# A decoder layer on one core: attention values in 32-column tiles, turned as they are made, with smaller decay, gate and rotation products

**Profile.** How to read it: one execution, slowest core, us unless ns; L and a number is a source line. 1 busy time by engine, 2 the same in 40 slices (tenths; PEclk the granted TensorE clock), 3 DMA queues, 4 the chain that set the end, 5 groups by cost and what they waited for, 6 DMA issues and landing times.

```text
span 1482.9 us, 38226 instructions
## 1 busy us (share of the span) xinstructions
PE 1395.5 (94%) x15843; PEld 923.7 (62%) x15868; DVE 1182.2 (80%) x3196; ACT 832.5 (56%) x1599; POOL 219.3 (15%) x221
## 2 busy tenths in 40 slices
PE   6988999999999999999999999999999988899999
PEld 4655666655766566655766566655766557756765
DVE  6557889987898879987897888987898868965663
...
DMA packets 20212, 31.27 MB, mean 21 GB/s; under 512 B 1480, under 2 KB 17864, under 8 KB 19784
## 3 DMA queue, kind: packets, MB, share of 16 engines
...
## 4 chain that ended last, share of the span: by engine, by line
PE 78%; DVE 14%; ACT 5%; issue 2%; DMA 0%; another core or an unknown queue 0%; POOL 0%; SPq 0%; ACTq 0%; DVEq 0%
PE bank L2141 15%; PE bank L1818 7%; PE bank L2079 6%; PE bank L1688 6%; PE four L1909 4%; PE bank L2064 4%; PE bank L2042 4%; PE bank L1713 3%; PE bank L1821 3%; PE four L1953 3%; PE bank L1738 2%; PE four L1713 2%; PE bank L1720 2%; PE four L1959 2%; PE bank L1694 1%
## 5 line engine op out<-in xcount | busy, mean ns | idle before, releaser
L2141 PE MATMUL bank<-w_sb,cs 128*128 128x512 f32 x512 | 245.6, 598 | 1.0 <-ACT qkv L1031 0.2
L738 POOL TENSOR_TENSOR decayed<-state,pk 128x512 f32<-128x512 f32 x64 | 79.4, 1240 | 801.0 <-DVE state L1416 801.0
L2141 PEld LDWEIGHTS bank<-w_sb,cs 128*128 128x128 f32 x512 | 93.8, 190 | 91.0 <-issue 82.7
L1031 ACT ACTIVATE cs<-bank 128x512 f32<-128x512 f32 x112 | 66.7, 595 | 148.1 <-PE bank L1694 79.5
L2079 PEld LDWEIGHTS bank<-vx_sb,cs 128*128 128x128 f32 x896 | 108.9, 189 | 24.2 <-ACT cs L981 17.0
L2079 PE MATMUL bank<-vx_sb,cs 128*128 128x136 f32 x896 | 118.4, 283 | 3.9 <-ACT cs L981 1.9
L1818 PE MATMUL bank<-hT,w_sb 128*128 128x512 f32 (+1 forms) x224 | 110.0, 614 | 3.3 <-DVE rotb L1261 0.8
L981 ACT COPY cs<-bank 128x512 f32<-128x512 f32 x114 | 66.4, 582 | 72.8 <-PE bank L2064 72.8
L1275 DVE SCALAR_TENSOR_TENSOR qkv<-pre,l_sb,qkv 128x512 f32<-128x512 f32 x144 | 99.3, 745 | 0.0
L1628 DVE SCALAR_TENSOR_TENSOR cs<-cs,rwt 128x256 f32<-128x256 f32 x196 | 85.3, 492 | 15.5 <-ACT cs L1031 15.2
L973 ACT ACTIVATE cs<-cs 128x1024 f32<-128x1024 f32 x60 | 63.3, 1055 | 40.2 <-DVE cs L1506 40.2
...
## 6 DMA issues: line engine op xcount, KB each, us to landing
...
```

What stands on the lines that cost most here:

```text
L738: fin("dec", tt(decayed[:, :, :, :], state[:, :, :, :], eGC[:, c, :].unsqueeze(1).unsqueeze(3).to_broadcast([P, 4, G * B, DH]), ALU.mult))
L2141: mm(dst, x1T[:, k, b * TB:b * TB + TB], ew[:, k, ep * 512:ep * 512 + 512], start=k == 0, stop=False)
```

**Timings so far.**

| | before |
|---|---|
| Profiled span | 1482.9 us |
| TensorE matmul busy (PE) | 1395.5 us, 94% |
| Weight load (PEld) | 923.7 us, 62% |
| VectorE (DVE) | 1182.2 us, 80% |
| ScalarE (ACT) | 832.5 us, 56% |
| GpSimd (POOL) | 219.3 us, 15% |
| Chain that ended last | PE 78%, DVE 14%, ACT 5%, issue 2% |
| Mean granted TensorE clock | 0.994 |
| 120 to 600 us (480 us) | PE 459.80, DVE 410.87, ACT 284.22 us busy |
| 960 to 1320 us (360 us) | PE 338.44, DVE 296.72, ACT 207.80 us busy |

**Task.**

```python
# per batch b, head h (16 of them, 16 channels each), half f: 1024 queries, 64 keys
p[f]  = softmax(q[f] @ k[f].T * 8 ** -0.5)
o     = p[0] @ v - lam * (p[1] @ v)
o     = o * rsqrt(mean(o * o over the head's 16 channels) + 1e-5) * subln_w
x     = x + o.reshape(tokens, 256) @ Wp + bp
```

```python
p2     = (hidden @ cond_in_W) as pairs (re, im)
states = scan(state = rotate(state, theta) + p2)        # 64 rotations
cond   = rmsnorm(states); deltas = cond @ delta_W       # q, k, v, beta
beta   = sigmoid(ctrl_beta + delta_beta); g = sigmoid(ctrl_decay)
# in chunks of 16 tokens: sums of log g within the chunk, and over the whole chunk
```

**Patch.** The values product now has the probabilities moving and the values stationary. The probabilities are stored half by half, so that a transposed block of 128 rows is two heads of one half. For each unit there are 16 products, each with 128 rows, 32 stationary columns and 128 moving columns, four of them in the four 32-column groups of the array. `vpair` holds two heads' values for the product, `opair` ones for the row sums, so that sums and values come in the same shape with channels on the partitions. ScalarE makes the reciprocal of the sums by Ln and Exp (`den`), VectorE multiplies and subtracts, and the head norm sums over 16 channels by a product with the block matrix `bones` (`asum`), so that `turn3` is gone. The decay sums within a chunk and over it are read from the product that already made the row sums (`grow`), and the two products of `decay` are gone. The 32 gate columns are made as four 128-token blocks in four column groups (`db`), which makes one transpose of the four in `btr`. The second half of the rotation input and of its inverse come by DMA of the two halves of the partitions (`swap`) and not from products (`rot.1`, `unrot`). The orders, the wait counts and the number of identity products in KEEP are set anew for all engines.

```diff
@@ -115,217 +115,214 @@
     "steady": {
         "pe": steps('''
-        decay +gate.1 sum.2 grow -turn2.0 sum.3 -turn2.1 -qx.0.0 -qx.0.1 +cond -sc.0.0 -qx.1.0 -qx.1.1 -sc.0.1 vturn
-        raw.0 raw.1 -sc.1.0 -sc.1.1 -pt.0 raw.2 -pt.1 raw.3 -pv.0.0 -pv.0.1 raw.4 raw.5 -sc.2.0 -sc.2.1 -pt.2 raw.6
-        raw.7 -pt.3 +db -pv.1.0 -pv.1.1 -sc.3.0 -sc.3.1 -pt.4 +proj.0.0 -pt.5 +proj.0.1 -pv.2.0 -pv.2.1 +btr -sc.4.0
...
+        grow sum.2 +gate.1 -turn2.0 -qx.0.0 sum.3 -qx.0.1 +cond -turn2.1 vturn -sc.0.0 -qx.1.0 -sc.0.1 -qx.1.1 raw.0
+        raw.1 -sc.1.0 -sc.1.1 -pt.0 raw.2 -pt.1 raw.3 -pv.0 raw.4 raw.5 -sc.2.0 -sc.2.1 -pt.2 raw.6 raw.7 -pt.3 -pv.1
+        -sc.3.0 +db -sc.3.1 -pt.4 +proj.0.0 -pt.5 +proj.0.1 -pv.2 -sc.4.0 +btr d1.0 +brep.0 -pt.6 -sc.4.1 -pt.7
...
-        ax = cs[:, 5, :].rearrange("p (b h v) -> p b h v", b=B, h=H)
-        at2 = cs[:, 6, :]
-        ta = cs[:, 7, 0:256].rearrange("p (n v) -> p n v", v=DH)
+        axT = channels(5)
+        arsT = channels(6)
+        ta, den = [cs[:, 7, 2 * TB * n:2 * TB * n + 2 * TB].rearrange("p (f t) -> p f t", f=2) for n in range(2)]
         ye = cs[:, 4:6, :].rearrange("p s (r n) -> p (s r) n", r=2)
         comb = tokens(6)
         ot = tokens(6)
         gT = cs[:, 7, T:2 * T]
...
+            def swap(dst, src, event_):
+                for n in range(2):
+                    sp.dma_start(dst[64 * n:64 * n + 64, :], src[64 - 64 * n:128 - 64 * n, :]).then_inc(event_.sem, 16)
+            def rotated(i):
+                if i == 0:
+                    sp.wait_ge(su["angles"], 1)
+                sp.wait_ge(ev["p_sb"].sem, ev["p_sb"].at(i))
+                swap(rotb, swapped, p_in)
+                sp.wait_ge(ev["y"].sem, ev["y"].at(i))
+                swap(swapped, rota, y_in)
...
+                def rot():
+                    up("rot_ps")
+                    if i:
+                        act.wait_ge(ev["z"].sem, ev["z"].at(i - 1))
+                    fin("p_sb", nc.scalar.copy(swapped[:, :], room(i, "rot")[:, :]))
...
+                def den_(u):
+                    log_exp()
+                    up("pv_ps", u + 1)
+                    if u:
+                        up("a_num", u)
+                    o_s = values_bank(j)[:, :].rearrange("p (f x t) -> p f x t", f=2, x=2)
+                    ch.do(A(den, o_s[:, :, 1, :], ACT.Ln))
+                    fin("den", A(den, den, ACT.Exp, scale=-1.0))
...
-                    fin("asq", A(at2[:, 512 * p:512 * p + 512], ax[:, 2 * p:2 * p + 2, :, :].rearrange("p b h v -> p (b h v)"), ACT.Square))
+                    fin("asq", A(pair(p, arsT), pair(p, axT), ACT.Square))
...
-                    part = ars[:, 32 * p:32 * p + 32]
-                    inv_sqrt(ch, part, part, eps5, 1.0 / DH, "ars")
-                def turn3(p):
-                    turned("t3", p, pair(p, n2T), halves_of(wide(j, p)[:, :]))
+                    inv_sqrt(ch, pair(p, arsT), halves_of(wide(j, p)[:, :]), eps5, 1.0 / DH, "ars")
...
+                        up("p_sb")
+                        fin("rot_sb", tt(r3(rota[:, :]), r3(swapped[:, :]), cosb, ALU.mult))
                         return
-                    fin("rot_sb", tt(r3(rotb[:, :]), r3(room(i, "rot", 1)[:, :]), sinb, ALU.mult))
+                    dve.wait_ge(p_in.sem, p_in.at(i, 32))
+                    fin("rot_sb", tt(r3(rotb[:, :]), r3(rotb[:, :]), sinb, ALU.mult))
...
                 def decay(k):
-                    if k == 0:
...
+                    link(V.tensor_copy(GCp.rearrange("p (g n) -> p g n", g=G), four[:, 2:4, CH - 1:512:CH]))
+                    for n in range(2):
+                        ch.wait(masked[n])
+                        link(red(Gp[:, 32 * n:32 * n + 32], M3[:, 32 * n:32 * n + 32, :], AX.X, ALU.add))
...
-                        fin("psub", tt(prob[:, 4 * a:4 * a + 4, :, :].rearrange("p h f n -> p f h n"), sc[a].rearrange("p (f h) n -> p f h n", f=2),
-                                       mx[:, a, :].rearrange("p (f h) -> p f h", f=2).unsqueeze(3).to_broadcast([P, 2, 4, NK]), ALU.subtract))
...
-                    ov = values_bank(j)[:, 0:272].rearrange("p (n v) -> p n v", v=17)
                     if k == 0:
-                        up("pv_ps", u + 1)
-                        shared_[0] = link(V.reciprocal(rr, ov[:, :, 16]))
+                        up("den", u + 1)
+                        if u:
+                            up("a_sb", u)
+                        o_s = values_bank(j)[:, :].rearrange("p (f x t) -> p f x t", f=2, x=2)
+                        fin("a_num", tt(ta, o_s[:, :, 0, :], den, ALU.mult))
                         return
-                    ch.wait(shared_[0])
-                    tav = ta.rearrange("p (h f) v -> p h f v", f=2)
-                    if k == 1:
-                        r2 = rr.rearrange("p (h f) -> p h f", f=2)
-                        shared_[0] = link(ts(r2[:, :, 1], r2[:, :, 1], nlam, None, ALU.mult))
-                    elif k == 2:
-                        shared_[0] = link(tt(ta, ov[:, :, 0:16], bc(rr, DH), ALU.mult))
-                    else:
-                        fin("a_sb", tt(ax[:, b, 8 * hc:8 * hc + 8, :], tav[:, :, 0, :], tav[:, :, 1, :], ALU.add))
-                def anorm(p, k):
-                    part = ars[:, 32 * p:32 * p + 32]
-                    if k == 0:
-                        up("asq", p + 1)
-                        fin("asum", red(part, at2[:, 512 * p:512 * p + 512].rearrange("p (n v) -> p n v", v=DH), AX.X, ALU.add))
-                        return
+                    up("a_num", u + 1)
+                    fin("a_sb", stt(axT[:, hc, b * TB:b * TB + TB], ta[:, 1, :], nlam, ta[:, 0, :], ALU.mult, ALU.add))
+                def anorm(p):
                     up("ars", p + 1)
-                    ax3 = ax[:, 2 * p:2 * p + 2, :, :].rearrange("p b h v -> p (b h) v")
-                    fin("an", tt(ax3, ax3, bc(part, DH), ALU.mult))
+                    fin("an", tt(pair(p, n2T), pair(p, axT), pair(p, arsT), ALU.mult))
...
-                def rot(n):
-                    if n == 0:
-                        up("turn1_a")
-                        up("turn1_v")
-                        if i == 0:
-                            pe.wait_ge(ld_cin, 16)
-                    dst = emptied("rot", n)
-                    fin("rot_ps", over_k(dst[:, :], lambda k: cin[:, k, n * P:n * P + P], lambda k: hT[:, k, :]))
-                    leave("rot_sb", i, n + 1)
-                def unrot():
-                    up("y")
-                    dst = emptied("unrot")
-                    fin("y2_ps", mm(dst[:, :], C("swap"), rota[:, :], start=True, stop=True))
-                    leave("z", i)
+                def rot():
+                    up("turn1_a")
+                    up("turn1_v")
+                    if i == 0:
+                        pe.wait_ge(ld_cin, 16)
+                    dst = emptied("rot")
+                    fin("rot_ps", over_k(dst[:, :], lambda k: cin[:, k, :], lambda k: hT[:, k, :]))
+                    leave("p_sb", i)
...
                 def db():
                     up("cond")
                     dst = emptied("db")
-                    fin("db_ps", controls(dst[0:32, :], 1024, 32))
+                    tiled()
+                    for part in range(KC + 1):
+                        for b in range(B):
+                            at = slice(b * TB, b * TB + TB)
+                            lhs, rhs = (ctrl[:, part, 1024:1056], hT[:, part, at]) if part < KC else (dw[:, 768:800], rotb[:, at])
+                            last = mm(dst[32 * b:32 * b + 32, 0:TB], lhs, rhs, start=part == 0, stop=part == KC)
+                    fin("db_ps", last)
                     leave("db_exp", i)
                 def btr():
                     up("lg")
                     dst = emptied("btr")
-                    for b in range(B):
-                        last = nc.tensor.transpose(dst[:, 32 * b:32 * b + 32], lgT[:, b * TB:b * TB + TB], ident[0:32, 0:32])
-                    fin("lt_ps", last)
+                    fin("lt_ps", nc.tensor.transpose(dst[:, 0:P], lgT, ident))
                     leave("lgc", i)
...
-                def decay():
-                    up("xpand", 2)
+                def grow():
+                    up("lrep")
                     if i:
                         pe.wait_ge(ev["x1"].sem, ev["x1"].at(i - 1, 2))
-                    mm(bank[2][:, :], C("tri"), xpand, start=True, stop=True)
-                    fin("gsum_ps", mm(bank[3][:, :], C("negones").to_broadcast([P, P]), xpand, start=True, stop=True))
-                def grow():
-                    up("lrep")
-                    up("gsel")
                     for g in range(G):
                         for b in range(B):
                             last = mm(bank[2 + g][:, b * P:b * P + P], lrep[:, b * D + g * P:b * D + g * P + P], C("triblk"), start=True, stop=True)
                     fin("grow_ps", last)
...
-                def pv(u, n):
+                def pv(u):
```

(91 more changed lines are left out.)

420 lines of the change are left out of this document (186 added, 234 removed).

**Outcome.** Faster: a run takes 2.9% less time than it did.

The kernel after takes 1439.13 us (median; 1435.86 to 1441.66), the kernel before 1483.54 us: a ratio of 0.9713 with a 95% interval of 0.9696 to 0.9731, 44 us less. Forecast were 1385 us and a gain of 98 us; the time lies above the range of 1345 to 1430 us. The direction was right, the size was 2.2 times too large.

What follows compares the result with a forecast made beforehand. TensorE, busy 1395.5 of 1482.9 us, was taken to set the time until VectorE is met. It would lose about 108 us, with 10 us given back: 1483.6 - 98 = 1385 us, range 1345 to 1430.

Steps and rivals of the forecast that it cites:

- The values product: TensorE's values product: four 128*32 tiles take 132 to 187 ns, so 135 us become 75, a saving of 60.
- The smaller products: On TensorE, rotation loses 15 us, inverse rotation 8, decay 17, gate columns 17; norm sums less transposes add 9.
- the rest of TensorE's work was taken as unchanged: TensorE's total: only the listed products change, about 108 us lost; scores and identity products have no term.
- VectorE is met later than TensorE: Product-to-quotient path grows two operations per unit, VectorE's share rises towards 84%: 10 us given back; VectorE loses some 40.
- The strongest way to the other side: TensorE's 32-column tiles do not overlap: values 270 us, gates don't shrink, time about 1600 us; chance of slower 0.05.

**Why the direction was right and the size was not.**

**The values product.** The claim was that four products of 128 rows and 32 columns share the array, and that 135 us become about 75. This step held: 129 us became 68, if each of TensorE's instructions is counted up to the start of the next. A unit's product takes 1.08 us in place of 2.12. Steady groups of 8 instructions start 0.22 us apart, 27 ns for one, where one instruction on the full array with 136 moving columns takes 132 ns. So four tiles together take 4 x 27 = 108 ns, less than one instruction on the full array. The Trainium skill, page "TensorE: Matmul & The Clock Gate", section "Part 3: Packing small matmuls", reports a 2.38-fold gain for three column tiles side by side; the trace agrees that column tiles run side by side, here four of them. With the values product at full width again and all else of the new kernel kept, the kernel took 1497.7 us against 1439.1. These 58.6 us are the main cause of the measured gain, and more than all of it.

**The smaller products.** Forecast were 57 us less for rotation, decay and gates, and 9 more for the norm sums. Counted so, they came to 49 less and 10 more. This step held; the sizes were a little high because the groups' busy times count the overlap with their neighbours.

**The step that failed: the rest of TensorE's work was taken as unchanged.** The sum added up what the diff's arithmetic removes, 108 us, and gave 10 us back for new waits. But the change also sets the orders and the number of identity products anew, and this was priced at nothing. TensorE's busy time fell by 37 us. Of the 71 us that are missing, 22 are in the scores, 29 in the identity products, 8 in the smaller products that the change was about, and 12 in all the rest. The waits went the other way: they fell by 12 us. Three things took back what the products gave:

1. The scores' halves were pulled apart in three of eight units of a steady step. Two products on different 32-row tiles ran side by side only where they stood together: 8 instructions in 1.14 us together, 4 in 1.13 us alone. Put together again by moving three entries of the order, with nothing else changed, the kernel took 1417.7 us, 21.5 less, and the scores 77.3 us instead of 97.7.
2. In the same stretch the clock fell. In four of the five steady steps the granted clock was 0.5 for 3.4 to 6.8 us, that is 1.2 of 2.4 GHz; the fall that was looked at came right after two halves of scores and two sets of 32x64 tiles. With the halves together the steady steps had no such stretch, and the mean clock was 0.998 instead of 0.987. This is inside the 21.5 us. Halves apart are not the whole condition: with the values at full width and the halves still apart only one of the five steady steps dipped. And in the kernel before, with its own order and only the values in tiles, the clock was at half speed for 20 us past the head, against 3.4 us without the tiles. The same page of the Trainium skill, section "Part 1: The HAM clock gate", says that a monitor sets the clock by how busy the array has been of late. If busy means that an instruction is in flight, this trace does not agree: one was in all of the 4.00 us before the fall.
3. The head got 109 identity products ahead of the first norm sum, 24.5 us of them, where the operand was ready after about 15. With 62 of them the kernel took 1432.3 us, 6.8 less.

Points 1 to 3, added up as if independent (no run had them together), are 28 of the 54 us by which the forecast missed. For the other 26 us no run shows the cause. The trace shows where a part of them is: in the head, before the first expert product. There the change took 24.0 us off the other products, and the identity products rose by 31.9 us (42.9 to 74.8), so the head got 3.2 us longer. Only 47 of these products were taken out in a run. The 12 us of the rest are spread over expert products, the recurrence's products, projections and transposes, some of it work that ran in the clock's dips.

**VectorE is met later than TensorE.** The forecast gave 10 us for this, and the new kernel did not need them: TensorE's waits between rows went from 76.8 to 65.0 us, and VectorE's share stayed at 80%, where a rise towards 84% was forecast. Two sizes beside it were off without harm: VectorE lost 26 us and not some 40, as one of its two remaining operations takes 428 ns in place of 338, and ScalarE gained 70 us (832.5 to 902.9) and not 54.

But the small waits are not a property of the tiles. In the kernel before, the tiles alone gave 7 us (1474.9). TensorE's waits rose by 28 us there, 13 of them because the next transposes now waited 17.0 us (4.4 before) for a four-operation division on VectorE that frees their bank, and the scores took 11 us more, because in 17 units the second half started too late to run beside the first. With two of the four operations left out (the reciprocal of the sums and the scaling) and the bank freed one earlier that kernel took 1455.4 us. The other 34 us of the 61 come through only in the new arrangement. Its order is a candidate that was not run alone, and the clock's dips in the old one are at most some 9 us of them, by an estimate from their length.

**The strongest way to the other side**, that column tiles of 128 rows do not overlap, did not happen.
